# Adding per-batch maxima through two rows of one matmul instead of four small matmuls, with the expert weights loaded later

## What was changed

From group 3 on, the maxima are two more rows of the operands: the stationary operand `parts` grows by two rows of ones, and the moving operand is `rows`, in SBUF that `hT` uses later. Its first 96 rows are a selector, written out for all 4096 columns on the host and loaded after the second quarter of x, and its last two rows are the two parts of the negated maxima, laid out batch after batch by two transfers that ScalarE issues. Groups 0 to 2 keep the four small products. The loads of the first expert weights, of w2 and of b2 wait until both rows have landed.

```diff
+ROWS = 3 * B + 2
+OLD = 3
...
-        parts = sb("parts", [3 * B, S], BF16)
+        parts = sb("parts", [ROWS, S], BF16)
...
+        rows = hT[:].rearrange("p u c k -> p (u c k)").bitcast(BF16)[0:ROWS, 0:TOK]
...
             for c in range(NC):
                 sp.dma_start(xa[:, c * CB:(c + 1) * CB, X0:X0 + D],
                              x[c * CB:(c + 1) * CB].rearrange("b s d -> s b d")).then_inc(x_in[c], 16)
+                if c == 1:
+                    sp.dma_start(rows[0:3 * B, :], selector).then_inc(selector_in, 16)
...
+            sp.wait_ge(rows_in, 32)
             for u in range(2):
                 load_fc1(u, u)
             sp.dma_start(w2t[:].rearrange("p e c d -> p (e c d)"), fc2T).then_inc(w2_in, 16)
...
             early = 2 * (NG - 2)
+            act.wait_ge(parts_ready, 2)
+            for i in range(2):
+                act.dma_start(rows[3 * B + i:3 * B + i + 1, :],
+                              parts_m[i * B:(i + 1) * B, :]).then_inc(rows_in, 16)
             for g in range(NG):
                 act.wait_ge(arg_mm, g + 1)
...
+            dve.memset(parts[3 * B:ROWS, :], 1.0)
...
-                pe.matmul(ps_arg[u][:, :], parts[:],
-                          sel[:, g * G:(g + 1) * G, None].to_broadcast([3 * B, G, S]),
-                          start=True, stop=False, skip_group_check=True)
-                for k in range(G):
-                    b = g * G + k
-                    pe.matmul(ps_arg[u][:, k * S:(k + 1) * S], sel[0:2 * B, b:b + 1].to_broadcast([2 * B, S]),
-                              parts_m[:], start=False, stop=False, skip_group_check=True)
+                if g < OLD:
+                    pe.matmul(ps_arg[u][:, :], parts[0:3 * B, :],
+                              sel[:, g * G:(g + 1) * G, None].to_broadcast([3 * B, G, S]),
+                              start=True, stop=False, skip_group_check=True)
+                    for k in range(G):
+                        b = g * G + k
+                        pe.matmul(ps_arg[u][:, k * S:(k + 1) * S], sel[0:2 * B, b:b + 1].to_broadcast([2 * B, S]),
+                                  parts_m[:], start=False, stop=False, skip_group_check=True)
+                else:
+                    if g == OLD:
+                        pe.wait_ge(selector_in, 16)
+                        pe.wait_ge(rows_in, 32)
+                    pe.matmul(ps_arg[u][:, :], parts[:], rows[:, g * G * S:(g + 1) * G * S],
+                              start=True, stop=False, skip_group_check=True)
...
+        "selector": np.ascontiguousarray(np.repeat(c[0:3 * B, SEL_:SEL_ + B], S, axis=1)),
```

More of the change, by code:

```diff
@@ L64, with build @@
 CW = SHIFT_ + 3
+ROWS = 3 * B + 2
+OLD = 3
 H = 2
-def build(nc, x, xT, params, codes, consts, itok, fc1T, fc2T, b2s, out):
+def build(nc, x, xT, params, codes, consts, selector, itok, fc1T, fc2T, b2s, out):
     table = nc.dram_tensor("gather_table", [TOK, RW2], F32, kind="Internal").ap()
@@ L198, in build @@
         score_mm = sem("score_mm")
+        selector_in = sem("selector_in")
+        rows_in = sem("rows_in")
         sm_ready = sem("sm_ready")
@@ L253, in _ @@
                              x[c * CB:(c + 1) * CB].rearrange("b s d -> s b d")).then_inc(x_in[c], 16)
+                if c == 1:
+                    sp.dma_start(rows[0:3 * B, :], selector).then_inc(selector_in, 16)
             def load_fc1(e, u):
                 sp.dma_start(w1t[:, u, :], fc1T[:, bass.ds(e * F, F)]).then_inc(w1_in[u], 16)
+            out_t = out.rearrange("(b s) d -> s b d", s=S)
+            table_t = table.rearrange("(b s) d -> s b d", s=S)
+            sp.wait_ge(rows_in, 32)
             for u in range(2):
@@ L262, in _ @@
                          b2s.rearrange("(o e) d -> o (e d)", o=1).to_broadcast([P, E * D])).then_inc(b2_in, 16)
-            out_t = out.rearrange("(b s) d -> s b d", s=S)
-            table_t = table.rearrange("(b s) d -> s b d", s=S)
             for c in range(NC):
```

## The program it belongs to

```python
scores = jnp.einsum('bsa,a->bs', jnp.tanh(jnp.einsum('bsd,da->bsa', x, W1) + b1), v)
p = softmax(where(mask, scores[:, None, :], -1e30), axis=-1)       # per batch: 128 x 128
pooled = jnp.einsum('bjl,bld->bjd', p, x) / cnt[..., None]
w = (tanh(pooled @ gate_w.T) + 1) * 0.5
vals, idx = top_k(w.T, 512)                                        # 8 experts
y = layernorm(pooled[idx], gamma, beta)
o = gelu(y @ fc1.T + b1) @ fc2.T + b2
out = x + pooled.at[idx].add(o * vals)
```

## Baseline

| | |
|---|---|
| median of 3 runs | 170.67 us (169.86 to 172.38) |
| the profiled execution's own time | 171.18 us |
| its span in the profile | 169.4 us |
| TensorE busy | 125.1 us (74%) |
| VectorE busy | 85.7 us (51%) |
| ScalarE busy | 52.6 us (31%) |
| GpSimd busy | 103.0 us (61%) |
| transfer engines, mean rate | 132 GB/s |
| granted TensorE clock over the span | 0.836 |
| share of the chain that ended last: GpSimd, issue, TensorE, VectorE, DMA | 39%, 20%, 19%, 8%, 8% |

### Its profile

The page is one execution under the profiler, slowest core; times in us unless marked ns, Lnnn a source line. Parts: engine busy times, 40 slices in busy tenths (PEclk is TensorE's granted clock), DMA queues, the critical chain, the costliest instruction groups (busy, mean ns, idle before and its releaser), DMA issues.

```text
span 169.4 us, 2474 instructions
## 1 busy us (share of the span) xinstructions
PE 125.1 (74%) x751; PEld 87.8 (52%) x751; DVE 85.7 (51%) x325; ACT 52.6 (31%) x141; POOL 103.0 (61%) x95
## 2 busy tenths in 40 slices
PE   7897999712126889999999999994596499906700
PEld 2133577511112355868975876853564478904600
DVE  1596266778787799669634624520620623204100
ACT  3022277458788000005006052341033024401300
POOL 4004057784043105777777878887887878787584
PEclk9999999965555597559968999999789879985895
DMA  3999989999812401344421555536346334343333
GB/s 88 358 334 291 416 342 272 282 277 273 163 56 82 134 0 24 94 113 112 150 88 63 158 81 81 140 33 137 53 33 154 49 31 84 31 80 33 31 31 31
DMA packets 25562, 22.37 MB, mean 132 GB/s; under 512 B 1808, under 2 KB 22160, under 8 KB 25424
## 3 DMA queue, kind: packets, MB, share of 16 engines
q1 hardware_dynamic: 19520, 15.67, 31.4%
q0 software_dynamic: 5696, 6.46, 22.2%
q10 hardware_dynamic: 336, 0.12, 0.3%
HBM read 13.69 MB, written 8.55 MB: 131 GB/s over the span
## 4 chain that ended last, share of the span: by engine, by line
POOL 39%; issue 20%; PE 19%; DVE 8%; DMA 8%; ACT 2%; ACTq 1%; DVEq 0%; SPq 0%; POOLq 0%
POOL out L333 24%; POOL zg L323 15%; DMA zg<-gather_table,idx 3%; PE quad L700 3%; DMA xTs<-in_xT 3%; PE pair L764 2%; DMA out<-xTs,idx 2%; ACT junk L402 2%; PE quad L764 2%; PE bank L750 2%; PE bank L752 2%; PE pair L789 1%; DVE pick L537 1%; PE pair L786 1%; PE bank L745 1%
## 5 line engine op out<-in xcount | busy, mean ns | idle before, releaser
L333 POOL DMA_INDIRECT out<-xTs,idx x32 | 48.6, 1519 | 11.4 <-issue 9.5
L323 POOL DMA_INDIRECT zg<-gather_table,idx x32 | 32.7, 1021 | 18.9 <-DVE idx L600 9.5
L416 ACT ACTIVATE hT<-quad,pf 128x512 f32<-128x512 f32 x28 | 18.9, 687 | 68.4 <-PE quad L845 68.3
L858 PEld LDWEIGHTS bank<-w2t,hT 128*128 128x128 f32 x256 | 33.7, 208 | 3.2 <-issue 2.9
L845 PE MATMUL quad<-yT,w1t 128*128 128x512 f32 (+1 forms) x80 | 34.1, 577 | 1.1 <-issue 0.8
L858 PE MATMUL bank<-w2t,hT 128*128 128x128 f32 (+1 forms) x256 | 34.2, 291 | 0.0
L845 PEld LDWEIGHTS quad<-yT,w1t 128*128 128x128 f32 x80 | 17.3, 228 | 12.9 <-issue 11.6
L613 DVE TENSOR_SCALAR zn<-zg 128x128 f32<-128x128 f32 x32 | 9.2, 364 | 27.1 <-DMA zg<-gather_table,idx 27.1
L630 DVE TENSOR_TENSOR osum<-bank,b2t 128x256 f32<-128x256 f32 x16 | 6.7, 421 | 20.4 <-PE bank L858 20.4
L831 PE MATMUL pair<-pf,zn 128*128 128x128 f32 x32 | 6.7, 329 | 13.3 <-DVE zn L613 13.3
L299 POOL TENSOR_TENSOR pg<-xa,pg 128x512 f32<-128x512 f32 x8 | 9.4, 1184 | 8.9 <-DVE pg L512 8.9
(11 more groups left out here) (137 smaller groups left out, 172.2 us busy)
## 6 DMA issues: line engine op xcount, KB each, us to landing
gather_table<-pg SPq DMA_DIRECT2D x4, 552.0 KB, 5.6
xTs<-in_xT SPq DMA_DIRECT2D x8, 256.0 KB, 5.7
xa<-in_x SPq DMA_DIRECT2D x4, 512.0 KB, 8.1
w1t<-in_fc1T SPq DMA_DIRECT2D x8, 256.0 KB, 3.2
w2t<-in_fc2T SPq DMA_DIRECT2D x1, 2048.0 KB, 10.2
out<-pg SPq DMA_DIRECT2D x4, 512.0 KB, 4.0
gather_table<-pg SPq DMA_DIRECT2D x4, 512.0 KB, 6.0
b2t<-in_b2s SPq DMA_DIRECT2D x1, 512.0 KB, 11.0
```

The costliest lines, as they stand in the source:

```text
L323: pool.indirect_dma_start(zg[:, e % RING, j, :], None, table, bass.IndirectOffsetOnAxis(ap=idx[:, e, j:j + 1], axis=0)).then_inc({0: gathe ...
L333: pool.indirect_dma_start(out, bass.IndirectOffsetOnAxis(ap=idx[:, e, j:j + 1], axis=0), o[:, e, j, :], None, compute_op=ALU.add if e else ...
L416: act.activation(hT[:, u, c, :], ps_f[c], ACT.Gelu_apprx_tanh, bias=pf[:, bass.ds(e * FC + (B1S_ + c), 1)]).then_inc(gelu_ready, 1)
L858: mm = pe.matmul(ps_o[h][:, j * D:(j + 1) * D], hT[:, u, c, t * P:(t + 1) * P], w2t[:, bass.ds(e, 1), c, :].rearrange("p o d -> p (o d)"), ...
```

## Expected

The prediction took TensorE's instruction stream in the pooling loop as the limit, with nothing downstream hiding it. 170.67 us less 1.65 for removed products plus 0.2 of stall gave 169.2 us, range 168.0 to 171.0.

## On the chip

The kernel now needs 0.62% less time.

The changed kernel took 169.71 us at the median of 20 runs (168.57 to 170.77), the kernel before 170.45 us (169.86 to 172.38). The ratio is 0.9938, 95% interval 0.9917 to 0.9959: about 1.06 us faster, between 0.7 and 1.4 us. The two medians alone lie 0.74 us apart: the ratio weighs all runs, and four of the kernel before took 172.1 to 172.4 us. In a second measurement of both kernels medians and ratio agree on 1.1 us (170.60 and 169.52 us, 0.9938). The time lies inside the forecast range; 1.45 us had been forecast.

The account below looks back on a forecast made before the run.

Parts of the forecast that it names:

- That TensorE sets the pace of the pooling stage: Pooling loop: TensorE's instruction stream sets the pace, two starts of the selector product lying 1.81 us apart.
- that ScalarE can follow: Pooling loop: ScalarE idles 0.44 us before each exponential, more than the cut per group, so it follows.
- that nothing behind hides the stage: After pooling: last logits feed threshold search and first gather's indices, so the whole rest moves forward by about 1.6 us.
- What a group saves: Groups 3 to 7: removing four 128-column products saves 0.33 us each, 1.65 us in all; the remaining product takes no longer.
- The stall for the rows: Ahead of group 3: row transfers land between 21 and 22.3 us, product starts at 21.94; 0.2 us of stall charged.
- The two issues: ScalarE, before its first exponential: both row transfer issues, about 0.4 us each, fit in its wait there.
- The other two charges: Added transfers and later expert weights: beyond the 0.2 us stall, no time was charged for them.
- That selector, transfers and later weights cost nothing more: Ahead of group 3: 0.79 MB of selector, two small transfers and later weights add nothing beyond 0.2 us of stall.
- That the deferred weights come early enough: Expert weights: they come some 6 us later but first serve after the gather at 65 us, so should cost nothing.
- The strongest way to the other side: Group 3: row transfers queue behind x and selector, take 9 us instead of 4.3, stall about 4 us, giving 173.0 us.

## Looking back

### Why the prediction came close, and which terms were mis-sized

**The main cause of the outcome.** The change shortens the pooling stage by 2.0 us, and at group 3, the first in the new form, TensorE's wait for the two row transfers takes about 0.9 us of that back at the median, by an amount that varies from run to run; the rest of the kernel keeps its length. The two numbers that show it: without the wait, on rows of zeros, the kernel took 168.61 us against 170.6 us before; with the wait but 0.29 MB less selector in front of the row transfers it took 168.40 us, ratio 0.9872 (0.9841 to 0.9903), while the changed kernel stands at 0.9938 (0.9917 to 0.9959) of before, 1.06 us faster. The wait cost 0.9 us by the first (169.52 us in the same measurement) and 1.1 us by the second.

**That TensorE sets the pace of the pooling stage, that ScalarE can follow, and that nothing behind hides the stage: right.** The groups fell from 1.81 to 1.38 us, ScalarE's idle time of 0.44 us a group was just enough to follow, and from the first gather to the end it took 104.4 us before and 104.3 us after.

**What a group saves: too small.** The prediction took the span of the four small products, 0.33 us, and gave the product that stays no change. A group saves 0.43 us, five groups 2.15 us instead of 1.65. The missing 0.10 us was in the row before the four products: the first product led the small ones by 0.31 us, and it leads the mask product by 0.22 us now, with the same 512 columns. Before, the weights of the small products were loaded only at 22.25 us, when their product began; in the changed kernel the mask weights are loaded as the new product starts (L750 is of the kernel before):

```profile
22.25 0.22 PEld L750 LDWEIGHTS bank<-parts_m,cb 64*128 64x128 bf16 x4 [0.33 <-issue]
...
22.35 0.10 PEld L770 LDWEIGHTS bank<-hT,parts 98*128 98x128 bf16 x1 [0.43 <-issue]
...
22.38 0.10 PEld L772 LDWEIGHTS bank<-masked,cb 128*128 128x128 bf16 x1
```

So removed instructions also took with them a wait at the seam to their neighbour. The lines suggest the late weight load as its cause; no run separates that from the new product's other moving operand, rows written out in place of one repeated column. The 0.22 us at a granted clock of 1.00, that is 2.4 GHz, agree with the formula for an isolated product in the Trainium skill, "TensorE: Matmul & The Clock Gate", section "Back-to-back issue gap": 512 columns over 2.4 GHz and a small rest, 216 ns. The same section gives 131 ns for a sustained stream of 512-column products; the spacing measured here, 0.22 us, is longer.

**The stall for the rows: the landing was right in the first profile, the price was too small.** The prediction gave the landing as 21 to 22.3 us and charged 0.2 us; its own terms, two issues of 0.4 us and 4.3 us to land behind 17.21, come to 22.3 and a stall of 0.4 us. In six profiles of kernels with the same transfers in front (x and the whole selector) the second row was in 4.9, 5.1, 5.1, 5.3, 6.0 and 6.3 us after the first issue, where group 3 can take 4.83 us without a stall. With the 0.12 us from the landing to the product that makes 0.2 to 1.6 us of stall, 0.7 us in the mean, as an estimate: the two profiles of the changed kernel itself, both of runs below its median, show 0.4 and 0.2 us. 2.0 less 0.7 gives 1.3 us, inside the measured 0.7 to 1.4 us. The number used, 4.3 us for a small transfer at the start of the kernel, was taken where the engines were 0.61 busy (1.2 to 5.5 us). Here they were full of x and the selector, whose transfers ended by 21.3 us, 1.0 us before the landing at 22.26; with the selector cut they ended by 19.5 and the landing came at 20.48. In all seven profiles in which the weights were held back the landing came 0.9 to 1.3 us after the large transfers had ended, the two late ones, 6.0 and 6.3 us, too: there they had ended by 22.0 and 22.2. The landing of a small transfer followed the draining of the large ones on another queue, and what varied was the draining. That is not the whole of it: with the weights issued early the engines stayed full, and the rows landed all the same, 6.1 us after the issue; what they waited for there stays open. The Trainium skill, "DMA: Bandwidth & Descriptors", section "Queues, rings and completion order", states that the write that raises the semaphore lands only after every earlier write of that transfer engine, across its queues; the seven profiles agree with it.

**The two issues: not free.** The prediction fitted both issues, at 0.4 us each, into ScalarE's wait before its first exponential. They took 1.21 us together (17.15 to 18.36), and the exponential started 1.19 us behind the first product of group 0 where it had started 1.06 us behind it. Before:

```profile
17.31 0.38 PE L745 MATMUL bank<-cb,parts 96*128 96x512 bf16 x1 [1.10 <-issue]
...
18.37 0.60 ACT L384 ACTIVATE pT<-bank 128x512 f32<-128x512 f32 x1 [1.70 <-PE bank L752]
```

After:

```profile
17.21 0.38 PE L759 MATMUL bank<-cb,parts 96*128 96x512 bf16 x1 [1.10 <-issue]
...
18.40 1.34 ACT L396 ACTIVATE pT<-bank 128x512 f32<-128x512 f32 x2 [1.83 <-PE bank L772]
```

These 0.13 us are still there when group 2 starts, and they close the account: 2.15 less 0.13 is 2.02 us, and without the wait for the rows the pooling stage took 14.13 us where it had taken 16.14.

**The other two charges.** That selector, transfers and later weights cost nothing more was right within the noise: with all of them and the old products the kernel took 1.0013 (0.9988 to 1.0038) of before. That the deferred weights come early enough was right too, though they were issued 8 to 9 us later (the first at 22.26 instead of 13.05) and not 6: the stretch from the first gather to the end kept its length. But what the deferral is worth for the row transfers stays open: with the weights issued early the stall in the one profile was 1.35 us, yet the median, 169.51 us, was that of the changed kernel.

**The sum.** The forecast was 1.65 less 0.2, 1.45 us. The runs show 2.15 saved, 0.13 lost to the issues and, by the medians, 0.9 lost to the wait: 1.1 us, and 1.06 was measured. So 0.5 us too little saving stood against about 0.8 us too little cost, and that the two errors nearly cancelled is luck; the mechanism, a shorter stage less a stall for the rows, was right. The strongest way to the other side, a landing after 9 us, was not seen: the longest was 6.3 us.

### What to carry to other kernels

When TensorE's stream is the limit, cost a removed product by the change of the spacing from its predecessor to its successor, not by its own duration. When a small transfer sits between a result and its use, take its landing from the moment that the large transfers issued before it have drained, not from the latency of a small transfer on engines with room, and load no bytes in front of it that nobody reads: 0.29 MB cost about 1.1 us here, half of the 2.0 us that the shorter stage brought. Count the issues too: two of them took 1.21 us of ScalarE here and made its next work 0.13 us late. Before reading a gain from two profiles, see where each of the two runs stands among its kernel's runs.

### What the runs showed of the hardware

TensorE's granted clock fell to half in the middle of the groups in one profile, that of the changed kernel with the loads of w2 and b2 issued behind the table stores (columns: length, busy us and count of TensorE, its weight loads, VectorE, ScalarE and GpSimd, granted clock, DMA share, GB/s):

```profile
18.00:19.00 1.00, 0.96 (x8) 0.40 (x6) 0.00 (x0) 0.65 (x2) 0.00 (x0) 1.00 1.20 292
19.00:20.00 1.00, 1.00 (x5) 1.00 (x6) 0.00 (x0) 0.55 (x1) 0.00 (x0) 0.58 1.19 289
20.00:21.00 1.00, 1.00 (x6) 0.65 (x4) 0.02 (x1) 0.00 (x0) 0.00 (x0) 0.50 0.90 216
21.00:22.00 1.00, 1.00 (x6) 0.51 (x6) 0.93 (x4) 0.00 (x0) 0.00 (x0) 0.50 0.02 4
```

Ahead of it TensorE had idled 1.09 us before group 0 and had then been busy for two microseconds; the same idle time with the same work behind it left the clock at 1.00, the level of 2.4 GHz, in the other nine profiles. Eight pooling products took 1.99 us in place of 1.18, and the stage took 15.70 us where the changed kernel has 14.36 and 14.55. The long runs of the kernel before, 172.14 to 172.38 us in 4 of 20 runs, may be such falls; none of them was profiled, so that is argued only.
